# Issuing the first four weight tiles without waiting for token blocks

### What is the reference?

```python
xn = layernorm(x)                                   # over 1024 features
gate, u = xn @ Wg.T, xn @ Wi.T                      # 1536 channels
y = causal_depthwise_conv4(u) + conv_b
ig, rg = sigmoid(y @ lru_Wi.T + bi), sigmoid(y @ lru_Wg.T + bg)
alpha = exp(-8 * softplus(lam) * rg)
h = scan(alpha, sqrt(1 - alpha**2 + 1e-6) * ig * y) # over tokens
hawk = (gelu(gate) * h) @ Wo.T
xr, xk = mix(xn, shift(xn), mu_r), mix(xn, shift(xn), mu_k)
ffn = sigmoid(xr @ W_r.T) * (relu(xk @ W_k.T)**2 @ W_v.T)
out = x + hawk + ffn
```

### Which lines change?

GpSimd issues weight tiles 0 to 3 one after another, ahead of its loop over the blocks. The four waits on landed blocks are gone from the loop. Nothing else differs.

```diff
+        for m in range(4):
+            first_weights(m)
         for b in range(NB):
-            if b == 2:
-                e.wait_ge(d_f[4], 16)
-                first_weights(0)
-            elif b == 3:
-                e.wait_ge(d_f[5], 16)
-                first_weights(1)
-            elif b == 4:
-                e.wait_ge(d_f[6], 16)
-                first_weights(2)
-            elif b == 5:
-                e.wait_ge(d_f[7], 16)
-                first_weights(3)
             normalize_first(b)
         for m in range(4, RING):
             first_weights(m)
```

### Where does the old version spend its time?

The page is one execution under the profiler, slowest core; times in us unless marked ns, Lnnn a source line. Parts: engine busy times, 40 slices in busy tenths (PEclk is TensorE's granted clock), DMA queues, the critical chain, the costliest instruction groups (busy, mean ns, idle before and its releaser), DMA issues.

```text
span 1352.6 us, 18330 instructions; the slowest of 8 cores (1351.5 to 1352.6 us)
## 1 busy us (share of the span) xinstructions
PE 1335.8 (99%) x6216; PEld 607.3 (45%) x6216; DVE 776.8 (57%) x715; ACT 679.1 (50%) x741; POOL 180.7 (13%) x334
## 2 busy tenths in 40 slices
PE   6999999999999999999999999999999999999998
PEld 3444444444444444444444444444444444444444
DVE  3863278764476247785657605878555740667623
ACT  4756676810265568661036457775105554877300
POOL 4111001111111101111111111001111111110110
PEclk9999999999999999999999999999999999999999
DMA  9989849989722524658962242556876223223584
GB/s 214 210 171 180 197 92 202 240 158 191 212 78 73 153 73 124 172 97 136 227 164 75 79 146 72 163 128 114 161 202 186 73 84 94 82 71 57 80 134 131
DMA packets 62298, 185.84 MB, mean 137 GB/s; under 512 B 8576, under 2 KB 8576, under 8 KB 62208
## 3 DMA queue, kind: packets, MB, share of 16 engines
q0 software_dynamic: 35328, 100.68, 37.8%
q1 hardware_dynamic: 26880, 83.98, 21.6%
HBM read 197.19 MB, written 34.63 MB: 171 GB/s over the span
## 4 chain that ended last, share of the span: by engine, by line
PE 98%; DMA 1%; SPq 0%; issue 0%; POOL 0%; DVE 0%; POOLq 0%; DVEq 0%
PE pb L322 98%; DMA xa<-xt 1%; SPq L877 0%; PE pb L333 0%; POOL y L763 0%; PE pb L341 0%; DVE xa L512 0%; POOL ring L768 0%; DVEq L511 0%; POOLq L761 0%; POOLq L780 0%
## 5 line engine op out<-in xcount | busy, mean ns | idle before, releaser
L322 PE MATMUL pb<-y,ring 128*128 128x512 bf16 x2304 | 497.9, 379 | 0.0
L322 PEld LDWEIGHTS pb<-y,ring 128*128 128x128 bf16 x2304 | 225.5, 98 | 271.8
L322 PE MATMUL pb<-xn,ring 128*128 128x512 bf16 x1536 | 332.6, 379 | 0.0
L322 PEld LDWEIGHTS pb<-xn,ring 128*128 128x128 bf16 x1536 | 150.4, 98 | 181.0 <-issue 0.6
L322 PE MATMUL pb<-xs,ring 128*128 128x512 bf16 x1024 | 226.2, 379 | 0.0
L457 DVE SCALAR_TENSOR_TENSOR tmp<-u,cv,tmp 128x1024 f32<-128x1024 bf16 x96 | 123.2, 1284 | 120.0 <-ACT tmp L625 114.9
L620 ACT ACTIVATE u<-pb 128x1024 bf16<-128x1024 f32 x48 | 49.3, 1027 | 252.1 <-PE pb L322 252.1
L322 PE MATMUL pb<-gg,ring 128*128 128x512 bf16 x768 | 169.0, 379 | 0.0
L447 DVE SCALAR_TENSOR_TENSOR xs<-xn,cv,sh 128x1024 bf16<-128x1024 bf16 x32 | 41.1, 1284 | 197.6 <-ACT sh L604 197.2
L322 PEld LDWEIGHTS pb<-xs,ring 128*128 128x128 bf16 x1024 | 100.1, 98 | 120.9
L705 ACT ACTIVATE tt<-pb 128x1024 f16<-128x1024 f32 x32 | 32.3, 1023 | 176.5 <-PE pb L322 176.4
(11 more groups left out here) (79 smaller groups left out, 962.6 us busy)
## 6 DMA issues: line engine op xcount, KB each, us to landing
xa<-x SPq DMA_DIRECT2D x32, 512.0 KB, 9.2
out<-xa SPq DMA_DIRECT2D x31, 512.0 KB, 7.1
xt_sb<-xt SPq DMA_DIRECT2D x27, 512.0 KB, 7.4
ring<-lwi_s POOLq DMA_DIRECT2D x36, 384.0 KB, 3.7
ring<-lwg_s POOLq DMA_DIRECT2D x36, 384.0 KB, 3.7
xt_sb<-x SPq DMA_DIRECT2D x24, 512.0 KB, 7.3
ring<-wo POOLq DMA_DIRECT2D x32, 384.0 KB, 7.5
ring<-wi_s POOLq DMA_DIRECT2D x36, 256.0 KB, 3.0
```

What stands on the lines that cost most here:

```text
L322: mm = e.matmul(psum[n % 4][:, h * HT:(h + 1) * HT], w[:, k * 128:(k + 1) * 128], moving(k, h), start=(k == 0), stop=(k == nk - 1))
```

### How long did it take before?

| | before |
|---|---|
| time, median of 3 (range) | 1354.07 us (1353.81 to 1355.42) |
| profiled execution: time, span of its slowest core | 1354.13 us, 1352.6 us |
| TensorE busy | 1335.8 us (99%) |
| VectorE, ScalarE, GpSimd busy | 57%, 50%, 13% |
| granted TensorE clock, all cores | 1.00 |
| chain that ended last | matmuls of line 322 98%, loads of token blocks 1% |

### What did the forecast say?

The prediction took TensorE to bound the kernel almost from end to end. Normalization of block 4 coming 5.0 us later, of which it took 4.4 us as the share may be less even, gave 1358.5 us, range 1354.0 to 1361.5 us.

### What happened to the run time?

The kernel now needs 0.53% more time.

| | before | after |
|---|---|---|
| time, median (range) | 1354.08 us (1353.81 to 1355.42) | 1361.9 us (1361.21 to 1362.99) |
| ratio after to before | | 1.0053, 95% interval 1.0043 to 1.0063 |
| profiled execution: span of its slowest core | 1352.6 us | 1359.7 us |
| TensorE busy | 1335.8 us | 1337.6 us |

The change makes the kernel slower by about 7.2 us by the ratio (0.0053 of 1354 us); the medians of the table lie 7.8 us apart. Executions in which the cores of one die ran at a lower granted clock are left out of all times and ratios here.

What follows compares the result with a forecast made beforehand.

Steps and rivals of the forecast that it cites:

- The stream cannot win anything back: TensorE's unbroken matmul stream, 1322.64 us from 26.55 us on, has no idle time to recover a later beginning.
- The sharing: Four tiles share 16 full DMA engines with blocks; block 5 lands near 22 us, block 4's normalization comes 5.0 us later.
- From there the old order: After block 4's normalization, transposes, warming matmuls and first groups run in the old order; block 7 is ready in time.
- The other side: Tiles' queue gets little of the engines, blocks land as before: 1352.9 us; chances faster 0.05, within 0.2% 0.23.
- the removed wait: GpSimd's wait on block 6 ahead of block 4's normalization; without it block 4 could be normalized about 1.2 us sooner.

### Why was the prediction right in its direction and too small?

The prediction had the time rise from 1354.07 us to 1358.5 us, with a range up to 1361.5 us; it rose to 1361.9 us, by about 7.2 us. The direction and its cause were right; a cost behind the late blocks, which the prediction put at nothing, was not.

The main cause is the one it named. The four weight tiles, issued at once, share the 16 DMA engines with the eight token blocks (from 10 to 15 us the blocks' queue moved 211 packets beside 215 of the tiles, and 415 alone before), and the blocks land later, which is 4.26 of the 7.21 us by which the stream of matmuls begins later: block 5 reached its statistics at 20.98 us instead of 14.80 us, block 6 at 24.14 us instead of 17.85 us, on the slowest cores. That the tiles' early place does it, and not the loss of the waits, was shown by taking out the waits alone with the tiles left in their places (ratio 1.0005, 0.9995 to 1.0015), and by its dose: two tiles ahead and two within GpSimd's loop gave a ratio of 1.0020 (1.0010 to 1.0030), four ahead 1.0053 (1.0043 to 1.0063). With the other two behind the last normalization it was 1.0051 (1.0033 to 1.0069), but there TensorE waited up to 2.5 us for the third tile.

*The stream cannot win anything back.* Right: the 6128 matmuls took 1322.64 us before and after, and began 7.21 us later.

*The sharing.* The mechanism was right. The prediction had block 5 near 22 us, block 7 near 25.3 us and the normalization of block 4 at 23.4 us; the statistics of blocks 5 and 7 began at 20.98 and 25.70 us and the normalization at 22.51 us. That term was 5.0 us and measured 4.1 us. That all four tiles would be through before block 5 was wrong: the third landed at 19.82 us and the last at 23.47 us, hardly ahead of block 6. Blocks and tiles took turns, 3.2 us a block and 3.5 us a tile, but the tiles started late: issued from 1.93 us on, their queue had 2.6% of the engines from 5 to 7.5 us, and 48.4% from 10 to 15 us. The prediction took 0.6 us off the 5.0 in case the share was less even; from 10 to 15 us it was even. The Trainium skill says in "DMA: Bandwidth & Descriptors", section "Queues, rings and completion order", that each DMA engine goes round between the queues that have work for it; the 211 and 215 packets of the two queues agree with it.

*From there the old order.* This is the step that failed: the prediction took what follows the normalization of block 4 (transposes, warming matmuls, first group) to run as it did before, only later, and so put ScalarE's order and TensorE's pace at nothing. Two costs were missed by that, together 2.95 of the 7.21 us on the slowest cores.

The first is a chain through ScalarE. The first group of eight matmuls needs the eviction of block 3, and ScalarE's program has it behind the deviation of block 6. Before, that eviction ended 0.7 us ahead of the first group; now it stood behind block 6's landing, and TensorE waited 1.29 us for it. So the block that the first group waited for was block 6, which was 6.3 us later, and not block 5.

The second is TensorE's pace. Its first eight matmuls took 3.42 us on the slowest core where they had taken 1.76 us: 0.43 and 0.22 us for 512 columns, the pace of 1.2 and of 2.4 GHz. Ahead of them TensorE had stood idle 1.3 to 2.2 us before each block's transposes and before the group, and before the change 0 to 1.5 us. The two warming matmuls just ahead of the group took 1.06 us in the timeline of both kernels, so the slow pace was there before too; on these cores it rose by the start of the group before, and now only behind the group. The page "TensorE: Matmul & The Clock Gate" of the Trainium skill, section "Part 1: The HAM clock gate (the "warmup" mystery)", says that the array's clock is halved after idling and released by activity; the trace agrees in that six warming matmuls after each block, instead of two, brought the eight matmuls back to 1.89 us in the timeline on all cores. Without them the pace differed from core to core, 1.89 to 3.57 us for the group, and the core with 1.89 us had stood idle nearly as long (0.69 to 1.87 us each time); what decides the moment at which the pace rises stays open.

On the slowest cores these sum up: the transposes of block 4 4.26 us later (19.86 to 24.12 us; 4.10 us of it the later normalization, 0.16 us the wait for the eviction of block 2, which ScalarE's order also holds back), the wait for the eviction 1.29 us, the slow group 1.66 us; together 7.21 us. With the eviction moved ahead and the longer warming together, the time was 1358.5 and 1358.8 us, 4.2 us over the kernel before, near the 4.4 us that the prediction had summed: what is left are the late blocks and, on the median of the cores, 0.45 us that the longer warming itself takes. By itself each of the two edits brought a ratio (1.0041 and 1.0038) whose interval overlaps the change's, so how the remaining 3 us divide between them rests on the traces and not on times.

*The other side.* The prediction's strongest way not to lose was that blocks keep their pace and the removed wait gives 1.2 us. Blocks did not keep it. And where they nearly did, with the waits alone gone, nothing was gained: on all eight cores the first group then waited 0.4 to 1.7 us, on four for the eviction of block 3 and on four for the first tile.

### What carries over to other kernels?

Loading something earlier than it is needed was not free here, where the DMA engines were already full: it took every second packet from what was needed first, and four tiles, of an estimated 2.0 us of all engines each (from their queue's share of the first 50 us before), moved the chain behind the blocks by 4.1 us. When a stage is delayed, follow every in-order engine's program from the delayed item and not only the chain that was critical before, as a step with 0.7 us to spare became the next wait here. And count in TensorE's pace when its idle times grow ahead of a stream.

### What had not been expected of the hardware

The granted clock does not show the slow pace. The windows of the kernel after (stretch, its length, TensorE's busy time and instructions, granted clock, DMA share, GB/s) stand at 1.00 where the first group ran at half pace, from 27.28 us on:

```profile
20.00:25.00 5.00, 2.75 (x19) 1.00 1.02 336
25.00:30.00 5.00, 3.71 (x11) 1.00 0.27 102
30.00:35.00 5.00, 5.00 (x41) 1.00 0.56 86
```

The same lines show that the DMA engines, full up to 25 us, are then used to 27% for 5 us: everything asked for has landed, and tiles 4 to 6 are issued only behind the last normalization, at 29.5 us. No use was made of that room.
